# Edge-window search and gather moved into the histogram phase, and half of the degree-sum batches left out

**Profile.** How to read it: one execution, slowest core, us unless ns; L and a number is a source line. 1 busy time by engine, 2 the same in 40 slices (tenths; PEclk the granted TensorE clock), 3 DMA queues, 4 the chain that set the end, 5 groups by cost and what they waited for, 6 DMA issues and landing times. The chain is left out here.

```text
span 14927.1 us, 152253 instructions
## 1 busy us (share of the span) xinstructions
PE 6303.3 (42%) x53249; PEld 4579.7 (31%) x53249; DVE 8979.6 (60%) x11042; ACT 2986.0 (20%) x3246; POOL 6885.3 (46%) x7013
## 2 busy tenths in 40 slices
PE   5225555777889455555555554476000000000000
PEld 4224444666888232322222222365000000000000
DVE  8469998998444699999999997101022222222222
ACT  0038881000555111111111111000011111111110
POOL 0133000000000477777777776100577777777775
PEclk9999998998999788888888887797555555555555
DMA  1425656775999211111111111595122222222221
GB/s 44 161 84 247 252 247 244 268 268 187 275 281 286 79 37 42 37 42 37 42 37 42 37 42 29 218 428 236 38 55 55 55 53 53 55 55 52 53 55 29
DMA packets 901710, 1805.16 MB, mean 121 GB/s; under 512 B 154596, under 2 KB 731266, under 8 KB 868994
## 3 DMA queue, kind: packets, MB, share of 16 engines
q1 hardware_dynamic: 658706, 1519.33, 28.7%
q0 software_dynamic: 224928, 175.95, 7.2%
q10 hardware_dynamic: 18000, 108.97, 1.8%
HBM read 1295.97 MB, written 507.75 MB: 121 GB/s over the span
## 5 line engine op out<-in xcount | busy, mean ns | idle before, releaser
L765 POOL DMA_INDIRECT fp_g<-HT,fp_ix x3224 | 3197.6, 992 | 3651.6 <-DMA fp_ix<-src 2653.0
L765 POOL DMA_INDIRECT atf_g<-KV,atf_ix x3224 | 3044.1, 944 | 1002.1 <-issue 982.9
L1392 PE MATMUL fp_psW<-fp_v,fp_hid 128*128 128x512 f32 x3224 | 1813.1, 645 | 1843.7 <-DVE fp_p L1462 1837.5
L1804 PE MATMUL acf_psT<-ident,acf_pad 128*128 128x128 f32 x3 | 0.9, 439 | 4223.0 <-DVE acf_pad L1765 4223.0
L1710 DVE TENSOR_TENSOR atf_prod<-atf_qo,atf_g 128x1664 f32<-128x1664 f32 x62 | 117.3, 1891 | 2013.0 <-DMA atf_g<-KV,atf_ix 2012.8
L2256 PE MATMUL d_ps<-d_tiles,parts 128*96 128x320 bf16 x8000 | 1206.8, 308 | 240.3 <-DMA d_tiles<-F 240.3
L1804 PEld LDWEIGHTS acf_psT<-ident,acf_pad 128*128 128x128 f32 x3 | 0.5, 212 | 4224.2 <-DVE acf_pad L1765 4224.2
L1392 PEld LDWEIGHTS fp_psW<-fp_v,fp_hid 128*128 128x128 f32 x3224 | 583.1, 201 | 2300.7 <-issue 1696.6
L2119 ACT CAST ba_blk<-ba_ps 128x1600 bf16<-128x1600 f32 x720 | 1058.5, 1567 | 356.5 <-PE ba_ps L2169 356.5
L2256 PEld LDWEIGHTS d_ps<-d_tiles,parts 128*96 128x96 bf16 x8000 | 984.4, 127 | 400.1 <-DMA d_tiles<-F 289.5
L1462 DVE TENSOR_TENSOR fp_p<-fp_psW,fp_vp 128x256 f32<-128x256 f32 x2418 | 1040.1, 485 | 0.0
(11 more groups left out here) (367 smaller groups left out, 11407.9 us busy)
## 6 DMA issues: line engine op xcount, KB each, us to landing
F<-ba_blk SPq DMA_DIRECT2D x40, 8000.0 KB, 20.7
d_tiles<-F SPq DMA_DIRECT2D x400, 800.0 KB, 6.1
tp_tiles<-F SPq DMA_DIRECT2D x200, 1600.0 KB, 12.1
d_tiles<-F SPq DMA_DIRECT2D x160, 2000.0 KB, 15.4
SC<-atf_rows ACTq DMA_DIRECT2D x62, 884.0 KB
EX<-zx_zero SPq DMA_DIRECT2D x32, 1612.0 KB
fp_ef<-in_efT SPq DMA_DIRECT2D x62, 832.0 KB
fp_g<-HT,fp_ix POOLq DMA_INDIRECT x3224
```

The lines of the kernel that those rows point to most:

```text
L765: pool.indirect_dma_start(out=g[:, b, c, :], out_offset=None, in_=table, in_offset=bass.IndirectOffsetOnAxis(ap=ix[:, b, c:c + 1], axis=0) ...
L1392: nc.tensor.matmul(two, hid[:, k, h * P:(h + 1) * P], v2[:, :, :].rearrange("p r w -> p (r w)"), start=True, stop=False)
```

**Timings so far.**

| | before |
|---|---|
| median of 3 runs | 14935.07 us (14932.89 to 14939.04) |
| profiled execution, its own time | 14929.01 us |
| its span | 14927.1 us |
| TensorE matmul busy | 6303.3 us (42%) |
| VectorE busy | 8979.6 us (60%) |
| ScalarE busy | 2986.0 us (20%) |
| GpSimd busy | 6885.3 us (46%) |
| DMA, mean over the span | 121 GB/s |

**Computes.**

```python
def _L0_gnn_ref(x, W1, b1, W2, b2, J, src, dst):
    ...
    deg_out = jax.ops.segment_sum(ones, src, num_segments=N)
    deg_inv = 1.0 / jnp.clip(deg_out, 1.0)

    def H_total(y):
        h = jnp.tanh(_gcn_left(y, W1, b1, src, dst, deg_inv, N))
        out = _gcn_left(h, W2, b2, src, dst, deg_inv, N)
        return jnp.sum(deg_out[:, None] * out)
    dH = jax.grad(H_total)(x)
    return dH @ J.T
...
h = jnp.maximum(_layernorm(x, axis=-1), 0.0)
x = x + _L0_gnn_ref(h, L0_gnn_W1, L0_gnn_b1, L0_gnn_W2, L0_gnn_b2, L0_gnn_J, src, dst)
# then three more layers on x: edge MLP and products, neighbour mean, attention
```

**Change tried.** The histogram phase becomes one phase that also zeroes the tables (in pieces of half the size), seeks the windows and gathers and transposes the edge tiles. VectorE does its part of the search before the one-hot work and after the twelfth of its 62 rounds of two batches; ScalarE now casts the tiles, TensorE transposes two of them after each batch of the last 25 rounds, and the transposed tiles go to HBM as `ENDS`, which the phase of the edge keys loads again. Four phases disappear. In the degree sums `JS` is halved, so that the keys are padded to 3240 steps only, and three batches of 27 steps are made and multiplied in each block where there were six.

```diff
-JS = 6 * JB
+JS = 3 * JB
...
+def histogram_and_windows(nc, m, a, key, result):
+    H, L, CH, K = 26, HCOLS, 10, WG // 5
+    ROUND = T // (2 * H)
+    FIRST, PLAIN = 12, ROUND - WG // 2
+    ZT = T // 2
+    with Phase(nc, "hw") as ph:
         keyp, keyj = ph.sb("keyp", [P, T, 2], BF16), ph.sb("keyj", [P, T, 2], BF16)
         hotp = ph.sb("hotp", [P, 2, H, P], BF16)
         hotj = ph.sb("hotj", [P, 2, H, NB], BF16)
         zb = ph.sb("zb", [P, P], BF16)
         one = ph.sb("one", [P, 2, BLOCKS * JS], BF16)
+        zero = ph.sb("zero", [P, ZT])
+        headi = ph.sb("headi", [P, HROWS], I32)
+        headf = ph.sb("headf", [P, HROWS])
+        lim, cnt, rowf = (ph.sb(k, [P, WG]) for k in ("lim", "cnt", "rowf"))
+        rowi, winix = ph.sb("rowi", [P, WG], I32), ph.sb("winix", [P, WG], I32)
+        lower = ph.sb("lower", [P, CH, L], BF16)
+        got = ph.sb("got", [P, WG, 2, WCAP], I32)
+        flt = ph.sb("flt", [P, 2, 2, WCAP])
         acc = ph.ps("acc", [P, 512])
+        ps = [ph.ps(f"ps{k}", [P, 512]) for k in range(2)]
+        names = ("dv", "hot", "used", "zs", "done", "keyed", "single", "padded", "kept", "blank", "zeroed", "made", "landed",
+                 "rowed", "sought", "started", "floated", "turned", "moved", "stored")
+        (dv, hot, used, zs, done, keyed, single, padded, kept, blank, zeroed, made, landed,
+         rowed, sought, started, floated, turned, moved, stored) = (ph.sem(k) for k in names)
+        fetched = [ph.sem(f"fetched{k}") for k in range(5)]
+        block = ph.ctx.enter_context(nc.Block())
+        seg = got.rearrange("p k e c -> p (k e c)")[:, 0:WG * L].rearrange("p (k l) -> p k l", k=WG)
+        ends = got.bitcast(F32)
+        flat = ends.rearrange("p k e c -> p (k e c)")
+        kf, kg = flat[:, 0:T], flat[:, T:2 * T]
+        @block.sync
+        def _(sp):
+            sp.dma_start(headi[:, :], a["dfirsts"].to_broadcast([P, HROWS])).then_inc(landed, 16)
+            sp.wait_ge(single, 2)
+            sp.wait_ge(padded, 1)
+            for k in range(2):
+                sp.dma_start(m["KEYS"][k], one[:, k, :]).then_inc(kept, 16)
+            sp.wait_ge(blank, 1)
+            ex = m["EX"][0:EP, :].rearrange("(p t) f -> p (t f)", p=P)
+            for k in range(2 * D):
+                sp.dma_start(ex[:, k * ZT:(k + 1) * ZT], zero[:, :]).then_inc(zeroed, 16)
+            exd = m["EXD"][0:EP, :].rearrange("(p t) f -> p (t f)", p=P)
+            for k in range(2):
+                sp.dma_start(exd[:, k * ZT:(k + 1) * ZT], zero[:, :]).then_inc(zeroed, 16)
+            for table, width in ((m["SC"], D), (m["SC34"], D + 2)):
+                sp.dma_start(table[EP:EP + 1, :], zero[0:1, 0:width]).then_inc(zeroed, 16)
+                sp.dma_start(table[EP + 1:EP + 1 + P, :], zero[:, 0:width]).then_inc(zeroed, 16)
+            sp.wait_ge(moved, 2 * WG + 4)
+            for e in range(2):
+                sp.dma_start(m["ENDS"][e].rearrange("p (k c) -> p k c", k=WG), ends[:, :, e, :]).then_inc(stored, 16)
+            sp.wait_ge(kept, 32)
+            sp.wait_ge(zeroed, 16 * (2 * D + 6))
+            sp.wait_ge(stored, 32)
+        @block.gpsimd
+        def _(pool):
+            pool.memset(zero[:, :], 0.0).then_inc(blank, 1)
+            pool.iota(lim[:, :], pattern=[[P * WD, WG]], base=0, channel_multiplier=WD,
+                      allow_small_or_imprecise_dtypes=True).then_inc(made, 1)
+            pool.wait_ge(rowed, 1)
+            for k in range(WG):
+                pool.indirect_dma_start(out=seg[:, k, :], out_offset=None, in_=a["dheads"],
+                                        in_offset=bass.IndirectOffsetOnAxis(ap=rowi[:, k:k + 1], axis=0)).then_inc(sought, 16)
+            pool.wait_ge(started, 1)
+            for k in range(WG):
+                for e, ids in enumerate(("srcq", "dstq")):
+                    pool.indirect_dma_start(out=got[:, k, e, :], out_offset=None, in_=a[ids],
+                                            in_offset=bass.IndirectOffsetOnAxis(ap=winix[:, k:k + 1], axis=0)
+                                            ).then_inc(fetched[k // K], 16)
+        @block.vector
+        def _(dve):
+            v = nc.vector
+            link = linker(dve, dv, Steps())
+            v.memset(zb[:, :], 0.0).then_inc(zs, 1)
+            v.memset(one[:, :, T:], -1.0).then_inc(padded, 1)
+            def count_lower(values, width):
+                for k in range(0, WG, CH):
+                    at = slice(k, k + CH)
+                    link(v.tensor_tensor(lower[:, :, 0:width], values(at), lim[:, at][:, :, None].to_broadcast([P, CH, width]), ALU.is_lt))
+                    link(v.tensor_reduce(cnt[:, at], lower[:, :, 0:width], AX, ALU.add))
+            link(v.tensor_scalar(kf, key[:, :], 1.0 / NB, 0.5 / NB - 0.5, ALU.mult, ALU.add))
+            link(v.tensor_scalar(kg, kf, MAGIC, -MAGIC, ALU.add, ALU.add))
+            link(v.tensor_copy(keyp[:, :, :], kg[:, :, None].to_broadcast([P, T, 2])))
+            link(v.scalar_tensor_tensor(keyj[:, :, :], kg[:, :, None].to_broadcast([P, T, 2]), -float(NB),
+                                        key[:, :, None].to_broadcast([P, T, 2]), ALU.mult, ALU.add))
+            dve.sem_inc(keyed, 2)
+            dve.wait_ge(landed, 16)
+            link(v.tensor_copy(headf[:, :], headi[:, :]))
+            dve.wait_ge(made, 1)
+            count_lower(lambda at: headf[:, None, :].to_broadcast([P, CH, HROWS]), HROWS)
+            link(v.tensor_scalar(rowf[:, :], cnt[:, :], -1.0, 0.0, ALU.add, ALU.max))
+            v.tensor_copy(rowi[:, :], rowf[:, :]).then_inc(rowed, 1)
+            def one_hot(to, keys, at, width):
+                return v.tensor_tensor(to.rearrange("p h (w o) -> p h w o", o=2),
+                                       m["iotab"][:, None, 0:width].rearrange("p h (w o) -> p h w o", o=2).to_broadcast([P, H, width // 2, 2]),
+                                       keys[:, at, None, :].to_broadcast([P, H, width // 2, 2]), ALU.is_equal)
+            def round_of_two(i):
+                for b in range(2):
+                    dve.wait_ge(used, i * 2 + b + 1)
+                    at = bass.ds((i * 2 + b) * H, H)
+                    one_hot(hotp[:, b, :, :], keyp, at, P)
+                    one_hot(hotj[:, b, :, :], keyj, at, NB).then_inc(hot, 1)
+            with dve.Fori(0, FIRST) as i:
+                round_of_two(i)
+            dve.wait_ge(sought, 16 * WG)
+            count_lower(lambda at: seg[:, at, :], L)
+            link(v.scalar_tensor_tensor(cnt[:, :], rowf[:, :], float(L), cnt[:, :], ALU.mult, ALU.add))
+            link(v.tensor_scalar(cnt[:, :], cnt[:, :], -1.0, 0.0, ALU.add, ALU.max))
+            v.tensor_scalar(winix[:, :], cnt[:, :], float(HEAD), None, ALU.mult).then_inc(started, 1)
+            with dve.Fori(FIRST, ROUND) as i:
+                round_of_two(i)
+            dve.wait_ge(done, 1)
+            link(v.tensor_copy(result[:, :], acc[:, 0:NB]))
+        @block.tensor
+        def _(pe):
+            pe.wait_ge(zs, 1)
+            nc.tensor.matmul(acc[:, 0:NB], zb[:, :], zb[:, 0:NB], start=True, stop=False).then_inc(used, 2)
+            def counts(i, b):
+                pe.wait_ge(hot, i * 2 + b + 1)
+                for c in range(H):
+                    last = nc.tensor.matmul(acc[:, 0:NB], hotp[:, b, c, :], hotj[:, b, c, :], start=False, stop=False)
+                last.then_inc(used, 1)
+            with pe.Fori(0, PLAIN) as i:
+                for b in range(2):
+                    counts(i, b)
+            with pe.Fori(PLAIN, ROUND) as i:
+                for b in range(2):
+                    counts(i, b)
+                    pe.wait_ge(floated, i * 2 + (b + 1 - 2 * PLAIN))
+                    pe.wait_ge(moved, i * 4 + (2 * b + 4 - 4 * PLAIN))
+                    for e in range(2):
+                        last = nc.tensor.transpose(ps[b][:, e * P:(e + 1) * P], flt[:, b, e, :], m["ident"][:, :])
+                    last.then_inc(turned, 1)
+            nc.tensor.matmul(acc[:, 0:NB], zb[:, :], zb[:, 0:NB], start=False, stop=True).then_inc(done, 1)
         @block.scalar
         def _(act):
             act.wait_ge(keyed, 2)
             nc.scalar.copy(one[:, 0, 0:T], keyp[:, :, 0]).then_inc(single, 1)
             nc.scalar.copy(one[:, 1, 0:T], keyj[:, :, 0]).then_inc(single, 1)
+            act.sem_inc(moved, 4)
+            def give(k):
+                nc.scalar.copy(flt[:, k % 2, :, :], got[:, k, :, :]).then_inc(floated, 1)
+            def take(k):
+                act.wait_ge(turned, k + 1)
+                for e in range(2):
+                    nc.scalar.copy(ends[:, k, e, :], ps[k % 2][:, P * e:P * (e + 1)]).then_inc(moved, 1)
+            for k in range(WG):
+                act.wait_ge(fetched[k // K], 32 * K)
+                if k >= 2:
+                    take(k - 2)
+                give(k)
+            take(WG - 2)
+            take(WG - 1)
...
 def edge_keys(nc, m):
...
+        ends = ph.sb("ends", [P, 2, WINS])
...
+        @block.sync
```

(105 more changed lines are left out.)

**After the run.** New time over old: 0.9512, so faster.

| | before | after |
|---|---|---|
| median | 14936.47 us (14932.89 to 14939.04, 4 runs) | 14200.74 us (14192.66 to 14233.85, 4 runs) |
| ratio | | 0.9512, 95% interval 0.95 to 0.9524 |
| span of the profiled execution | 14927.1 us | 14232.1 us |
| VectorE busy | 8979.6 us | 8380.0 us |
| TensorE matmul busy | 6303.3 us | 6025.5 us |

The kernel is 735.7 us faster by the medians. The profiled execution after, 14233.85 us, is the slowest of the four, so the stretches are compared by their own ends.

A forecast was written before the change was run, and what follows sets the result against it. The prediction took VectorE to bound the histogram and, before the change, the first product, then transfers the product. Gains of 255 and 432 us sum to 687 us, from 14935 to 14248 us, range 14165 to 14365.

The forecast's parts named there:

- about 255 us ahead of the build of the adjacency matrix: Between histogram and edge keys: hiding 377 us of zeroing, search and gather behind the histogram gains some 250 to 260 us.
- 432 us in the first product with it: First adjacency product: 40 blocks fall from 30.6 to 19.8 us each; at 22 us the gain is 90 us less.
- The new bound of the product: First adjacency product: transfers bound a block next, 19.1 us for 8.19 MB at 428 GB/s, taken as 19.8 us.
- The wait for the search rows: Front stretch: search rows wait behind the zeroing, which competes for the same DMA engines, about 45 us not hidden.
- the way to a slower kernel that the prediction named: Histogram phase: VectorE's bf16 work keeps GpSimd from writing gather descriptors; kernel would end near 15450 us; slower 0.03.
- the 11.6 us per gather: Histogram phase, slower case: if all 150 gathers took 11.6 us, the phase would last 1740 us.
- The write of the edge tiles and their reload: End of the histogram phase: writing the tiles to HBM and reloading them does not hide, about 40 us.
- The transposes: Histogram phase: transposes in TensorE's gaps, allowed 10 us.
- VectorE's search: Front stretch: VectorE's own share of the search does not hide, about 36 us.

**Why the prediction was right in direction and size, and where a step was wrong.**

**The main cause.** The prediction added up two gains, about 255 us ahead of the build of the adjacency matrix and 432 us in the first product with it, to 14248 us; measured were 304 and 430 us, and 14200.74 us. Two independent stretches became shorter. VectorE's one-hot batches had paced the first product with the adjacency matrix: VectorE was 99% busy there, and all of TensorE's idle time was waiting for it. With six batches of each block cut to three, the block fell from 30.6 to 19.67 us and the product by 430 us. Zeroing, search and gather ran in three phases of their own for 377 us and now run behind the histogram; the build of the matrix starts 304 us earlier. With the halved batches put alone into the kernel before, the block took 19.66 us and the kernel 14580.77 us, 403 us less than the kernel before run beside it; with the overlap alone the block stayed at 30.60 us, the build came 299 us forward and the kernel took 14665.1 us, 318.5 us less.

**The new bound of the product: right.** It was forecast that the transfers would take over, at 19.8 us a block for 8.19 MB. Measured: 19.67 us, at 415 GB/s with the DMA engines busy all the time. That 40 blocks at the forecast gain (432 us) meet the measured 430 us so closely is partly luck: the block gained 10.9 us and not 10.8, but the first of the 40 took 26.2 us before and 20.9 us after and gained only 5.3. TensorE, busy 639 of 700 us, looks as likely a bound; with two thirds of its degree-sum products left out it was busy 593 us and the block did not move, while its waits for tiles grew from 57.5 to 101.9 us. The Trainium skill, page "DMA: Bandwidth & Descriptors", section "Bandwidth", gives 425 GB/s for a 16 MB load issued by GpSimd on one core. The later product of this kernel, whose pieces SyncE loads, is within 1% of that at 428 GB/s.

**The wait for the search rows: wrong by four times.** While VectorE waits for the fetched rows of the search it makes no one-hots. The prediction put this wait at 45 us, because the zeroing competes for the same DMA engines. It was 11.2 us, although the zeroing ran beside all 50 fetches (104.5 to 242 us). With the zeroing started only after the search it was 6.0 us, so the zeroing costs 5.2 us, though the engines were busy throughout and moved 412 GB/s: the last fetch landed 7.9 us after its issue ended with the zeroing beside it, and 2.7 us after without. The Trainium skill, page "DMA: Bandwidth & Descriptors", section "Queues, rings and completion order", says that each DMA engine takes turns between the queues that have work, a packet at a time. This trace agrees in so far as the last search rows landed within 8.9 us of the start of their issue (193.49 to 202.35 us), with some 40 us of the zeroing still to come; that the turns go packet by packet is not shown here.

**The remaining 6 us** are put down to GpSimd's pace. Its 50 fetches start over 79.7 us beside the one-hot work (113.77 to 193.49 us), and started over 61.4 us before (673.98 to 735.39 us), when VectorE was idle. At the pace of before the last would have landed near 179 us, before VectorE stopped at 191.1 us, and there would have been no wait; this is an estimate from these rows, as no run let GpSimd go undisturbed. It is not the zeroing that slows them: with the zeroing started after the search they were issued at the same times. The Trainium skill, page "GPSIMD Engine Reference", section "Specifications", says that GpSimd shares its SBUF interfaces with VectorE and contends with some of its instructions; the trace agrees in direction: the last two fetches took 0.95 us each once VectorE had stopped, the first of them while TensorE still multiplied a batch, and the others nearly all 1.1 or 1.5 us, two in each 3.22 us of a one-hot batch. So the way to a slower kernel that the prediction named, one-hot work that holds up GpSimd, did occur, but at about 0.4 us per fetch; the 11.6 us per gather did not. That price was the most among 100 scatters of the kernel before, whose median was 1.44 us.

**The smaller terms.** The write of the edge tiles and their reload were put at 40 us: the end of the phase grew by 24.7 us and the start of the edge keys by 4.7 us. The transposes were allowed 10 us: the batches kept their 3.22 us, so nothing. VectorE's search was put at 36 us and took 15.4 and 24.4 us, while the shorter padding, which the prediction did not count, gave 5.4 us back. Together the front stretch cost 73 us of its 377 us. The forecast's own terms, 36, 45, 40 and 10 us, add up to 131 us and would have left 246 us of gain, not the 255 us that its sum uses; this slip made up for 9 us of the terms that were too large. The gain that was 49 us larger than forecast ahead of the build is why the kernel ended at 14200.74 us and not at 14248 us.

**What stays open.** The untouched product pass differed by up to 85 us between the profiled executions of the six kernels (its gathers started over 4192 to 4277 us), mostly in waits for the last gather of a chunk. With the halved batches alone, 82 us of a 438 us lead were lost there. The four kernels with three batches per block had the longer passes (4219 to 4277 us), the two with six the shorter (4192 and 4195 us), but there is one profile of each. Why these waits vary was not tried, and it limits what whole times can say here to some tens of us.

**What to carry to other kernels.**

Where an engine's side work paces a stretch, cutting it pays only down to the next bound (here from 30.6 to 19.67 us per block, though VectorE's work fell to 15.7 us), and another stage that reads the same data without the side work shows where that lies: 428 GB/s in the later product told the 19.7 us of the first within 3%. Work of engines that idle through a long phase can be hidden there for the most part, here 304 of 377 us; what is left is the share of the engine that paces the phase and the stores at its end. Small fetches beside a stream of large writes should be priced by the delay of the last one, 5.2 us here, not by the length of the stream.

**What the runs showed of the hardware that was not expected.**

TensorE's batch of 26 small matmuls became faster when more work was put behind it. TensorE near the end of the histogram before, which has no transposes:

```profile
503.99 2.35 PE L573 MATMUL hs_acc<-hs_hotj,hs_hotp 128*128 128x100 bf16 x26 [0.87 <-DVE hs_hotj L553]
```

And in the timeline after, where the transposes begin:

```profile
391.33 2.35 PE L640 MATMUL hw_acc<-hw_hotj,hw_hotp 128*128 128x100 bf16 x26 [0.88 <-DVE hw_hotj L610]
393.47 0.65 PE L651 MATMUL hw_ps<-ident,hw_flt 128*128 128x128 f32 x2
394.55 2.26 PE L640 MATMUL hw_acc<-hw_hotj,hw_hotp 128*128 128x100 bf16 x26 [0.43 <-DVE hw_hotj L610]
396.65 0.40 PE L651 MATMUL hw_ps<-ident,hw_flt 128*128 128x128 f32 x2
397.78 1.34 PE L640 MATMUL hw_acc<-hw_hotj,hw_hotp 128*128 128x100 bf16 x26 [0.73 <-DVE hw_hotj L610]
```

A batch took 2.35 us through the histogram so far and 1.35 us from here to its end; before, it took 2.35 us to the end. With the zeroing started only after the search the transposes began 5.2 us earlier (388.26 us), and the first batch of 1.35 us came 5.2 us earlier too (392.56 us), and in each of the four profiled kernels with these transposes the step comes within two batches of the first of them, so it goes with the transposes. The granted clock of the windows reads 1.00 both from 228 to 385 us and from 400 to 545 us, the level of 2.4 GHz, so that column does not show the step; the matmuls do. What in TensorE stepped stays open. VectorE paced the phase at 3.22 us a batch, and a batch of 2.35 us with the first two transposes' 0.65 us fits into that as well, so the step changed no time.
